# A CIN and MLP tower on one core: dense-row work moved behind the first moments, ones and diagonals reordered

**Profile.** One profiled execution on the slowest core, in us unless ns is written; L12 is line 12 of the kernel. 1 busy time (PEld: TensorE's weight loads), 2 busy tenths in 40 slices (PEclk: granted clock), 3 DMA queues, 4 the chain that ended last, 5 costly groups with the idle time before them and its releaser, 6 DMA issues.

```text
span 256.8 us, 6236 instructions
## 1 busy us (share of the span) xinstructions
PE 251.2 (98%) x2535; PEld 244.4 (95%) x2535; DVE 209.9 (82%) x430; ACT 170.9 (67%) x388; POOL 159.4 (62%) x168
## 2 busy tenths in 40 slices
PE   7999999999999999999999999999999999999995
PEld 7799999999999999999999999999999999999994
DVE  5887899999997999799989997899879996950101
ACT  5476629978767496749674967496749674976402
POOL 4778977777777777777777777777777760000000
PEclk9869999999999999999999999999999999999999
DMA  7681000013610240024112411241015111000000
GB/s 206 205 207 24 10 10 15 15 15 68 128 15 16 45 68 13 15 44 72 14 15 41 73 16 13 40 76 15 15 34 81 13 16 17 14 0 3 13 15 1
DMA packets 17916, 11.04 MB, mean 43 GB/s; under 512 B 6166, under 2 KB 17360, under 8 KB 17760
## 3 DMA queue, kind: packets, MB, share of 16 engines
q1 hardware_dynamic: 11728, 7.95, 11.4%
q0 software_dynamic: 5120, 2.63, 10.0%
q10 hardware_dynamic: 1040, 0.07, 0.3%
HBM read 9.95 MB, written 0.68 MB: 41 GB/s over the span
## 4 chain that ended last, share of the span: by engine, by line
PE 81%; ACT 16%; issue 1%; DVE 0%; POOL 0%; POOLq 0%; DVEq 0%
PE ring L739 36%; PE z_bank L773 11%; ACT block_e L880 10%; PE h_bank L811 6%; PE hot_p L722 5%; ACT block_e L887 4%; PE ring L703 4%; PE ring L798 3%; PE ring L800 3%; PE z_bank L650 3%; PE ring L765 2%; PE ring L722 1%; PE ring L692 1%; PE ring L786 1%; PE ring L669 1%
## 5 line engine op out<-in xcount | busy, mean ns | idle before, releaser
L364 POOL DMA_INDIRECT rows_e<-in_tbl_dram,ids_all x160 | 158.5, 991 | 51.0 <-issue 48.5
L739 PEld LDWEIGHTS ring<-block_e,pairs 128*80 128x80 f32 (+1 forms) x1024 | 95.8, 172 | 1.8 <-ACT block_e L887 1.4
L739 PE MATMUL ring<-block_e,pairs 128*80 128x44 f32 (+1 forms) x1024 | 96.8, 260 | 0.4 <-ACT early L897 0.2
L568 DVE TENSOR_TENSOR pairs<-emb_p,emb_t 128x512 f32<-128x512 f32 (+1 forms) x48 | 63.5, 1355 | 0.3
L773 PE MATMUL z_bank<-early,cubic_w 128*128 128x128 f32 x496 | 57.1, 276 | 0.0
L773 PEld LDWEIGHTS z_bank<-early,cubic_w 128*128 128x128 f32 x496 | 56.1, 192 | 0.1
L897 ACT ACTIVATE early<-ring 128x432 f32<-128x432 f32 x64 | 33.7, 530 | 15.4 <-PE ring L739 14.4
L880 ACT ACTIVATE block_e<-emb_t 32x256 f32<-32x256 f32 x64 | 42.1, 659 | 1.4
L529 DVE TENSOR_SCALAR cin<-cin,row_f 125x768 bf16<-125x768 f32 (+1 forms) x60 | 32.4, 625 | 0.2
L903 ACT ACTIVATE early<-ring 64x160 f32<-64x160 f32 x64 | 19.0, 296 | 17.9 <-PE ring L739 17.5
L568 DVE TENSOR_TENSOR pairs<-hot_p,emb_t 128x800 f32<-128x800 f32 (+1 forms) x32 | 28.2, 932 | 0.3
(11 more groups left out here) (113 smaller groups left out, 280.1 us busy)
## 6 DMA issues: line engine op xcount, KB each, us to landing
rows_e<-in_tbl_dram,ids_all POOLq DMA_INDIRECT x160, 2.4
cin<-gram_rows SPq DMA_DIRECT2D x6, 375.0 KB
cubic_w<-in_L_rec_W_dram SPq DMA_DIRECT2D x1, 1664.0 KB, 7.8
wt<-in_W_top_dram SPq DMA_DIRECT2D x2, 512.0 KB
parts<-in_tbl_dram SPq DMA_DIRECT2D x6, 125.0 KB
gram_rows<-early SPq DMA_DIRECT2D x8, 80.0 KB
gram<-gram_rows SPq DMA_DIRECT2D x8, 56.0 KB
early<-in_L_rec_W_dram SPq DMA_DIRECT2D x1, 338.0 KB, 3.5
```

Source lines behind the costliest of these rows:

```text
L364: nc.gpsimd.indirect_dma_start(out=rows_e[:, k % 2, f * K:(f + 1) * K], out_offset=None, in_=tables[f], in_offset=bass.IndirectOffsetOnAxi ...
L568: nc.vector.tensor_tensor(dst, in0, in1, ALU.mult).then_inc(pairs_ready, 1)
L739: mm = nc.tensor.matmul(bank[0:rows, to:to + Q * cols], pairs[:, u, b, r0:r0 + rows], view(block_flat[u], b * Q * QS + f0, [QS, Q], [1, co ...
```

**Starting point.**

| what | us |
| --- | --- |
| measured time, median of 3 runs (lowest to highest) | 258.53 (257.02 to 261.24) |
| time of the profiled execution / its span | 258.64 / 256.8 |
| TensorE busy (share of the span) | 251.2 (98%) |
| VectorE, ScalarE, GpSimd busy | 209.9, 170.9, 159.4 |
| W2 load: issued at / issue to landing | 2.31 / 7.8 |
| first W2 transpose (L692) on TensorE | 14.07 |
| CIN products (L703) on TensorE, start and length | 19.51, 9.04 |
| first tile's first moments on TensorE | 45.03 |
| second tile: first VectorE transpose / end of the first half's products | 58.65 / 68.67 |
| third tile: first moments on TensorE | 95.63 |

**Task.**

```python
# 1024 rows, 26 fields, embedding width 32, H1 = H2 = 128
e = jnp.stack([tbl_0[ids[:, 0]], ..., tbl_25[ids[:, 25]]], axis=1)   # rows x 26 x 32
x1 = einsum('bik,bjk,hij->bhk', e, e, W1) + b1
x2 = einsum('bik,bjk,hij->bhk', x1, e, W2) + b2
z = sum(concatenate([x1, x2], axis=1), axis=-1)                      # rows x 256
h = concatenate([z, dense_ctx], axis=1)                              # rows x 272
h = maximum(h @ W_top1 + b_top1, 0)                                  # 272 -> 512
h = maximum(h @ W_top2 + b_top2, 0)                                  # 512 -> 256
y = h @ W_top3                                                       # 256 -> 1
```

**Modification.** The transposes of the dense columns (four ring fills) go from ahead of the W2 transposes to behind the first tile's moments; the repeat of the dense rows' weights goes to just ahead of the first picks. Their inputs move to free columns of the odd half of pairs. The ones in block_e are written by ScalarE after the CIN drains in place of VectorE, and the rows of ones in pairs in three smaller pieces; the unused cells are cleared before the wait for the biases. The first fold stands ahead of the table split. The dense weights' split on VectorE follows the second one-hot and the row of ones. From the second tile on, ScalarE writes the T diagonals between the two halves of the others, and the first half's moments wait for eight of the twelve. Of the filler matmuls, the two ahead of the W2 transposes go, and the twelve behind the first sums become six. The spread of the third tile's ids is issued ahead of the W_top2 load.

```diff
...
+        ones_col = sb("ones_col", [P, 1])
...
+        free_at = 2 * NX * P + HOTS // 2
...
-        w_dense = acts[0:DC].rearrange("p c b -> p (c b)")[:, 0:N1]
-        w_repeat = acts[0:DC].rearrange("p c b -> p (c b)")[:, N1:N1 + DR]
+        w_dense = odd[0:DC, free_at + TILES * DR:free_at + TILES * DR + N1]
+        w_repeat = odd[0:DC, free_at + TILES * DR + N1:free_at + TILES * DR + N1 + DR]
+        dense_cols = odd[:, free_at:free_at + TILES * DR].bitcast(BF16)
...
@@ -230,8 +234,7 @@
 
         F_IDS = 0
         F_SPREAD = F_IDS + 1
-        F_DENSE = F_SPREAD + -(-2 * NX // 4)
-        F_W2T = F_DENSE + 4
+        F_W2T = F_SPREAD + -(-2 * NX // 4)
         F_GW = F_W2T + -(-NF // 4)
         F_CIN = F_GW + 1
 
@@ -243,7 +246,8 @@
         F_CW = F_PICK + 1
         F_M0 = F_CW + -(-NV // 4)
         HALF = 6
-        F_T1 = F_M0 + 2 * HALF + 1
+        F_DENSE = F_M0 + 2 * HALF
+        F_T1 = F_DENSE + 5
         PER_TILE = 2 * HALF + C1 + 1
 
 
@@ -272,11 +276,10 @@
         MADE_H0, MADE = MADE_AU + MADE_T, 2 * (MADE_AU + MADE_T) + Q
 
         DIAG = 3 * Q
-        N_INIT = Q + 1
         N_CONSTS = 1 + len(RUNS)
         N_W1, N_GW = 21, 3
         N_FOLD, N_FOLD_T, N_FOLD_CROSS = 35, 16, 17
-        WARM_UP = (8, 4, 2, 12)
+        WARM_UP = (8, 4, 6)
         N_HOT = CH + MORE
         N_UNUSED, N_DENSE = 4, 6
         N_SPLIT, N_RUNS = PARTS - 1, len(RUNS)
...
@@ -334,13 +337,13 @@
                 sp.wait_ge(gram_out, k * 16 + 16)
                 sp.dma_start(gram[0:G0, 0, :], rows[0:G0, :]).then_inc(gram_in, 16)
                 sp.dma_start(gram[N_AU:G1, 1, :], rows[G0:GT * T0, :]).then_inc(gram_in, 16)
+                if k + 2 < TILES:
+
+                    spread_ids(sp, k + 2, ids_rest[:, k * NX * P:(k + 1) * NX * P])
                 if k == 0:
 
                     sp.wait_ge(w_parts, 2)
                     sp.dma_start(wt2[:], w_top2.rearrange("(c p) n -> p c n", p=P)).then_inc(wt2_in, 16)
-                if k + 2 < TILES:
-
-                    spread_ids(sp, k + 2, ids_rest[:, k * NX * P:(k + 1) * NX * P])
             sp.wait_ge(y_copied, 1)
             sp.dma_start(out.rearrange("(t b) a -> t (b a)", b=P), y_rows).then_inc(y_out, 16)
             sp.wait_ge(y_out, 16)
...
-                nc.vector.memset(view(cin_halves, at + 9 * DC, [step, TILES], [1, DC]), 0.0).then_inc(dense_parts, 1)
+                nc.vector.memset(view(dense_cols, at + 9 * DC, [step, TILES], [1, DC]), 0.0).then_inc(dense_parts, 1)
-                copy(view(cin_halves, at, [step, TILES], [3 * DC, 3], [1, DC]),
...
+            def cells_unused():
+
+                for row, n, f0 in ((R_AA, GA, 0), (R_UU, GA, GA), (R_TT, GT, T0)):
+                    nc.vector.memset(view(cin, f0 * RW + row, [RW, n], [1, n_pairs(n)]), 0.0).then_inc(no_cells, 1)
+                nc.vector.memset(view(cin, R_ONE, [RW, NF]), 0.0).then_inc(no_cells, 1)
 
...
+            cells_unused()
             dve.wait_ge(b_in, 32)
             copy(view(w1_sym, R_ONE, [1, 1]), bias_in[:, 0:1], w1_ready)
...
@@ -480,8 +485,6 @@
                     view(cin, X_T + GA * GT, [1, GT], [RW, GA], [GT, GA]), folded)
 
             def fold_weights():
-                dve.wait_ge(drained, F_CIN_A)
-                fold(*FOLD_AA_U)
                 dve.wait_ge(drained, F_CIN_U)
                 fold(*FOLD_T)
                 fold_cross()
@@ -489,19 +492,8 @@
                 dve.wait_ge(drained, F_PICK)
                 fold(*FOLD_TT)
 
-            def ones_row(tile):
-                at = tile * 2 * UB * RS + R_ONE
-                nc.vector.memset(view(pairs[:].rearrange("p u b r -> p (u b r)"), at, [RS, 2 * UB]),
-                                 1.0).then_inc(init_ready, 1)
-
-            def ones(tile):
-                dve.wait_ge(odd_zeroed if tile else zeroed, UNITS // 2)
-                blocks = block_e[:, 2 * tile:2 * tile + 2].rearrange("p u b q f -> p (u b q f)")
-                for q in range(Q):
-                    nc.vector.memset(view(blocks[q * K:(q + 1) * K], q * QS, [Q * QS, 2 * UB], [QS - 1, 2]),
-                                     1.0).then_inc(init_ready, 1)
-                ones_row(tile)
-                dve.wait_ge(init_ready, (tile + 1) * N_INIT)
+            def ones_row(u, n):
+                nc.vector.memset(view(pairs_flat[u], R_ONE, [RS, n * UB]), 1.0).then_inc(init_ready, 1)
 
             def split_tables():
                 dve.wait_ge(raw_in, (NX + 1) * 16)
@@ -515,7 +507,7 @@
 
                 if k == 0:
                     dve.wait_ge(consts, N_CONSTS)
-                    dve.wait_ge(drained, F_DENSE)
+                    dve.wait_ge(drained, F_W2T)
                 elif k == 1:
 
                     dve.wait_ge(ring_full, F_M0)
@@ -621,20 +613,25 @@
                 add_parts(k)
                 transpose_t(k)
                 products_t(k, 0)
+                if k == 1:
+
+                    dve.wait_ge(ring_full, F_DENSE + 4)
+                    ones_row(3, 1)
                 products_au(k, 1)
                 products_t(k, 1)
 
             one_hot(0)
-            ones(0)
-            cells_unused()
+            ones_row(0, 2)
+            dve.wait_ge(drained, F_CIN_A)
+            fold(*FOLD_AA_U)
             split_tables()
             fold_weights()
             make_tile(0)
             one_hot(1)
 
+            dve.wait_ge(hot_ready, 2 * N_HOT)
+            ones_row(2, 1)
             dense_weights_left()
-            dve.wait_ge(hot_ready, 2 * N_HOT)
-            ones(1)
             for k in range(1, TILES):
                 make_tile(k)
                 if k + 1 < TILES:
@@ -661,7 +658,7 @@
                                 ident[:]).then_inc(ring_full, 1)
             warm_up(WARM_UP[1])
 
-            for n in range(F_SPREAD, F_DENSE):
+            for n in range(F_SPREAD, F_W2T):
                 bank = ring_bank(n)
                 pe.wait_ge(drained, F_IDS + 1)
                 for c, i in enumerate(range((n - F_SPREAD) * 4, min((n - F_SPREAD) * 4 + 4, 2 * NX))):
@@ -670,20 +667,6 @@
                                           view(ident[0:NX * TILES, :], x * TILES + k, [0, XP]), ids_t[:],
                                           start=True, stop=True)
                 mm.then_inc(ring_full, 1)
-
-            pe.wait_ge(w_dense_in, 16)
-            pe.wait_ge(w_ready, 3)
-            nc.tensor.matmul(h2_bank[0:DR, 0:N1], w_repeat, w_dense, start=True, stop=True).then_inc(w_repeated, 1)
-            pe.wait_ge(dense_parts, N_DENSE)
-            for n in range(4):
-                bank = ring_bank(F_DENSE + n)
-                for i in range(4):
-                    c, k = n // 2, n % 2 * 4 + i
-                    mm = nc.tensor.matmul(bank[0:DR, i * P:(i + 1) * P],
-                                          view(cin_halves, ((T0 + k) * RW + R1) * 2 + c * DR, [1, DR]),
-                                          upper_half(ident[:], (1, P)), start=True, stop=True)
-                mm.then_inc(ring_full, 1)
-            warm_up(WARM_UP[2])
             pe.wait_ge(w2_in, 16)
             w2v = w2_raw.rearrange("h (i l) -> h i l", l=NF)
             for n in range(F_W2T, F_GW):
@@ -707,7 +690,6 @@
             def pick_rows(k):
                 if k == 0:
                     pe.wait_ge(split, N_SPLIT)
-                    pe.wait_ge(w_copied, 1)
                 pe.wait_ge(hot_ready, (k + 1) * N_HOT)
                 if k:
                     pe.wait_ge(picked, k * N_RUNS)
@@ -729,7 +711,7 @@
             def moments(k, h):
                 u = k % 2 * 2 + h
 
-                pe.wait_ge(diag_ready, 2 * Q if k == 0 and h == 0 else k * DIAG + DIAG)
+                pe.wait_ge(diag_ready, k * DIAG + (2 * Q if h == 0 else DIAG))
                 pe.wait_ge(pairs_ready, k * MADE + (MADE, MADE_H0)[h == 0])
                 for s, (stationary, b0, nb) in enumerate(PLAN):
                     bank = ring_bank(half_fill(k, h) + s)
@@ -766,6 +748,17 @@
                                               stop=(c == len(chunks) - 1))
                     mm.then_inc(ring_full, 1)
 
+            def dense_inputs():
+                pe.wait_ge(dense_parts, N_DENSE)
+                for n in range(4):
+                    bank = ring_bank(F_DENSE + n)
+                    for i in range(4):
+                        c, k = n // 2, n % 2 * 4 + i
+                        mm = nc.tensor.matmul(bank[0:DR, i * P:(i + 1) * P],
+                                              view(dense_cols, (2 * k + c) * DR, [1, DR]),
+                                              upper_half(ident[:], (1, P)), start=True, stop=True)
+                    mm.then_inc(ring_full, 1)
+
             def sums(k):
                 pe.wait_ge(drained, half_end(k, 1))
                 for c, v in enumerate(CW):
@@ -812,20 +805,29 @@
                                           start=(c == 0), stop=(c == C1 - 1))
                 mm.then_inc(h2_full, 1)
 
+
+            pe.wait_ge(w_dense_in, 16)
+            pe.wait_ge(w_ready, 3)
```

(70 more changed lines are left out.)

**Predicted.** TensorE was taken to bound the kernel, busy 25.96 of 26.00 us in a middle tile. The second tile was to gain 3.8 - 1.44 - 1.86 + 1.34 = 1.8 us; forecast 256.9 us, range 255.2 to 258.9.

**Effect.** The kernel now needs 1.0% less time.

The changed kernel takes 255.24 us (median of 20 runs, 254.36 to 258.83), the kernel before 258.57 us (20 runs). The ratio is 0.990, with a 95% interval of 0.987 to 0.993: about 1% faster, a gain clear of the noise. The profiled execution's span went from 256.8 to 253.6 us. Some executions of one kernel are over 1.5% longer than its fastest; every ratio here leaves them out, so it can differ in the third decimal from the quotient of the medians.

The account below looks back on a forecast made before the run.

Parts of the forecast that it names:

- TensorE has almost none of that wait to win: Middle tiles: the new order of diagonals gives slack to ScalarE, but gains TensorE under 0.1 us a tile.
- the sum: Start of the second tile's moments: 3.8 - 1.44 - 1.86 + 1.34 = 1.8 us earlier, from what leaves TensorE's order.
- earlier start of the W2 transposes: Lead-in: 4.26 us removed ahead of them, but W2 lands near 10.3 us, so they move from 14.1: 3.8 us.
- 1.44 us of weight repeat: Lead-in: the repeat of the dense weights leaves the stretch before the W2 transposes and comes back before the picks.
- 1.86 us of dense transposes: Lead-in: they leave the stretch before the W2 transposes and come back behind the first moments.
- halved filler: Before the second tile's moments: the second filler of 2.68 us halves, a gain of 1.34 us.
- VectorE's folds: Lead-in: VectorE's fold and table split go ahead by about 2 us, so they should not hold the gain back.
- a limit at the third tile: Gathers: third tile's moments could start near 93.6 us against 95.63, limiting any gain to about 2 us; expected not to bind.
- The strongest way to slower: CIN products: without fillers the clock stays at half, their 9.04 us become 18; about 265.5 us; slower by over 2%: 0.03.

**Why the prediction was close, and which step failed.**

The forecast was 256.9 us with a range of 255.2 to 258.9; the time was 255.24 us, 0.04 us inside the fast edge. The direction was right, and the gain twice what was forecast (3.3 against 1.6 us by the medians). About half of the gain came from a step that the prediction put at almost nothing, and where its sum came out near, that was partly luck.

**The main cause of the gain is the new order of the diagonals, about half of it.** From the second tile on ScalarE writes the four T diagonals between the two halves of the eight A/U diagonals, and TensorE's first half waits for eight of the twelve (A, U and T are the program's groups of fields; the T fields are gathered last). With the old order put back alone the kernel took 257.14 us in place of 255.24, and with the new order alone the kernel before went from 258.41 to 256.76 us. That is 1.7 to 1.9 us of the 3.3, worked out from the medians. The distance from one tile's first moments to the next's shows it most plainly: 25.96 us in the kernel before and 25.95 us with the old order put back, 25.65 us in the changed kernel and with the new order alone. The two profiled executions of the changed kernel with the new and with the old order lie only 0.94 us apart at the last tile (222.33 and 223.27 us), because the new order costs 0.53 us in the second tile. These lines show how it gains, ScalarE's timeline in one middle tile of the kernel before (start, length, instruction):

```profile
139.86 0.25 ACT L845 ACTIVATE acts<-ring 128x96 f32<-128x96 f32 x1 [2.73 <-PE ring L722]
140.00 5.46 ACT L880 ACTIVATE block_e<-emb_t 32x256 f32<-32x256 f32 x8
145.49 2.00 ACT L887 ACTIVATE block_e<-emb_t 32x160 f32<-32x160 f32 x4
```

and in the changed kernel:

```profile
138.06 2.66 ACT L892 ACTIVATE block_e<-emb_t 32x256 f32<-32x256 f32 x4
140.75 2.02 ACT L899 ACTIVATE block_e<-emb_t 32x160 f32<-32x160 f32 x4
142.79 2.78 ACT L892 ACTIVATE block_e<-emb_t 32x256 f32<-32x256 f32 x4
```

Before, ScalarE could start its diagonals only once TensorE had made the picks, the one-hot matmuls that fetch the fields that are not gathered (idle 2.73 us, then 139.86 us), wrote eight A/U diagonals in 5.46 us and four T diagonals in 2.00 us, and TensorE began the tile's moments at 147.54 us, right after the last. That is a chain of 7.5 us from 140.00 us beside sums that began at 139.66 us and take 7.65 us up to the moments where nothing holds these: the diagonals ended last by about 0.2 us. Now the first half's moments need only the first eight of twelve, ready at 142.8 us, and they begin at 145.37 us, right behind the sums. The last four are written while TensorE works.

**The failed step: "TensorE has almost none of that wait to win: under 0.1 us a tile".** It measured 0.31 us a tile, 1.56 us over five distances. The step was read from the busy time, 25.96 of 26.00 us in a middle tile. A matmul's end is modelled in the profile, and the fall from 25.96 to 25.65 us a tile is hardly visible there: the window of the changed kernel is full as well. The page before told it in the row of TensorE's weight loads:

```profile
L739 PEld LDWEIGHTS ring<-block_e,pairs 128*80 128x80 f32 (+1 forms) x1024 | 95.8, 172 | 1.8 <-ACT block_e L887 1.4
```

They stood idle for 1.4 us in all until ScalarE's T diagonals were written, in six waits of 0.19 to 0.27 us, one in each tile from the third on. The chain on that page told it too, with ScalarE's diagonals in it for 14% of the span.

**The lead-in: the sum came out near, but what sets the second tile's start was something else.** The prediction took the start of the second tile to move by what leaves TensorE's own order: 3.8 us from an earlier start of the W2 transposes, less 1.44 us of weight repeat and 1.86 us of dense transposes that come back, plus 1.34 us of halved filler, together 1.8 us. Measured were 2.12 us there and 1.56 us at the third tile. The terms came out otherwise. The transposes started 4.06 us earlier (10.01 against 14.07 us; W2, issued at 2.31 us and landed 7.8 us later, was there at 10.1 us and not 10.3) and in this pair of profiles took 1.4 us less, because the clock had not fallen. The repeat took 1.02 us in its new place and the dense transposes 1.77 us. Some 1.8 us then went in waits that the sum did not have, worked out from the starts of each stretch.

A lead of TensorE was worth little in itself. The kernel before with only the new diagonals has the old lead-in, and its clock did not fall there: its TensorE was 2.32 us ahead of the changed kernel at the first sums (56.06 against 58.38 us), and yet its second tile's moments began at 69.24 us, after a wait of 2.68 us for VectorE, against 67.70 us. So the start was set by the second tile's rows and products. In the changed kernel the gathers are the path: VectorE's folds ended 3.8 us earlier than before (28.8 against 32.6 us, where the prediction had about 2 us), and it then waited 2.30 us for the first tile's rows; the last gather of the second tile starts at 58.97 us, its rows are used at 64.56 us, and moments follow 3.1 us later, at 67.70 us. The prediction named the gathers as a limit at the third tile and expected it not to bind; it bound at the first two. With six gathers fewer in these tiles, and no filler, the kernel took 252.37 us, and without the filler alone 256.24 us. The 1.34 us of halved filler were thus no gain by themselves: with all the filler cuts alone the kernel before became slower, 261.89 us against 258.41. That the sum's 1.8 us lies near the measured 2.12 us is luck.

**The clock was not the cause.** The profiled execution before ran its W2 transposes at 0.50 and the one after at 1.00, and by these two alone the gain would be put there. But over all executions, those whose mean granted clock was at least 0.998 had a median of 258.3 us before (12 of 25, those measured with the first experiments) and 254.8 us after (14 of 20): the gain is there without any marked fall of the clock. A fall still costs in the changed kernel: its six other executions had a median of 257.0 us. The strongest way to slower, half clock through the CIN products, did not come: they took 9.04 us before and after. A fall elsewhere was real: where TensorE idled 2.64 us ahead of the second tile, in the kernel before with its fillers cut, the clock went to half and the moments took 10.72 us in place of 6.00. The Trainium skill (TensorE: Matmul & The Clock Gate, "HAM oscillation — how this bites in real kernels") tells of the same pattern, a wait for data after which the next stretch of matmuls starts at the lower clock; this trace agrees, with a granted clock of 0.50 when the moments begin at 69.67 us. After the similar wait of 2.68 us, in the kernel before with only the new diagonals, the clock was still 1.00 when the moments began and 0.50 from 71 us on.

Open: which part of the rest, from 258.4 us to the 257.1 us of the changed kernel with the old order, comes from VectorE's lighter lead-in, the earlier fold or the moved dense work. None was run alone, and the interval of this rest, 0.993 to 1.000 of the kernel before, reaches no change at all. The 0.53 us that the new order costs in the second tile (third tile's moments at 93.54 us with the old order, 94.07 us with the new) is read from the traces: ScalarE stands idle 3.51 us for the rows gathered last with four A/U diagonals still unwritten, against 0.69 us with the old order. The copies of the dense weights (1.03 us of the chain) follow in both, so they alone do not make the difference. The old order kept in the second tile alone was not tried.

**What to carry to other kernels.**

An engine that is busy 99.8% of a stretch can still gain from a wait, when the ends of its work are modelled: compare the starts of the same instruction in consecutive tiles, read the idle time of TensorE's weight loads as well as that of its matmuls, and look for which engine holds the chain at the seam. One profile is one execution: set the starts beside those of a second one before a lead is put down to the change. When two stretches of two engines end within a few tenths of each other, let the consumer wait only for the part that it needs first. Before the bottleneck's early work is cut, find the queue behind it that runs at a fixed pace from the start (here 1.25 us a gather), and what the fillers were covering.

**What the runs showed of the hardware.**

The gathers have a pace of their own, 0.94 us and 0.30 us between two, and VectorE can stop it. The timeline of the kernel before, VectorE's two passes of the table split (L511, both inputs in SBUF) and the gathers beside them:

```profile
19.40 1.79 DVE L511 TENSOR_TENSOR parts<-parts 125x1600 f32<-125x1600 f32 x1
...
19.69 2.33 POOL L364 DMA_INDIRECT rows_e<-in_tbl_dram,ids_all  x1 [0.30 <-issue]
...
21.23 1.82 DVE L511 TENSOR_TENSOR parts<-parts 125x1600 f32<-125x1600 f32 x1
...
22.32 1.55 POOL L364 DMA_INDIRECT rows_e<-in_tbl_dram,ids_all  x1 [0.30 <-issue]
```

The first pass ends at 19.40 + 1.79 = 21.19 us and the gather at 19.69 + 2.33 = 22.02; the second at 23.05 and its gather at 23.87. Each gather ends 0.82 to 0.83 us after the pass, as if it did its work only then. During the folds (copies and adds from SBUF to SBUF, until 32.61 us) one took over five, and it too ends 0.82 us behind them, at 33.43 us:

```profile
28.21 5.22 POOL L364 DMA_INDIRECT rows_e<-in_tbl_dram,ids_all  x1 [0.31 <-issue]
```

In all, the gathers of the first tile lost 6.6 us so in the kernel before and 5.2 us in the changed one (durations above 0.94 us from the thirteenth to the eighteenth), and the last gather of the second tile began 1.33 us earlier (60.30 and 58.97 us). The Trainium skill (SBUF — State Buffer, "Who interferes with whom") says that VectorE and GpSimd share a pair of SBUF ports as an exclusive lock, which the loser waits out; the gathers beside the split agree. The same section reports that a tensor_tensor did not hold up a DMA in its probe; beside these two passes the gathers took 2.33 and 1.55 us in place of 0.94, and the measurement decides. Beside VectorE's products, of whose inputs one lies in PSUM (34.2 to 48.5 us), the gathers kept 0.94 to 0.95 us.

The fall of the clock near 10.5 us comes and goes. It was there in the profile of the kernel before (0.50 from 10.5 us on) and not in that of the run with only the new diagonals, whose lead-in is the same (1.00 from 8 to 20 us); it was absent in the profile of the changed kernel (1.00) and present in that of the run without the second filler (0.57 from 10 to 14 us), which is the same up to there.
